# First attention: x in three steps behind the parts' write, NF4 matrix 0 in two pieces; routing by replaced maxima

## The chip, the core and the metric

The kernel runs on one core of a Trainium2 chip. The metric is the device time of one execution in microseconds, the median of several. The engines are PE (matmul), DVE (vector), ACT (scalar), POOL (GpSimd) and SP (which issues DMAs); each runs its own queue in order and waits on semaphores.

## What is computed

Four layers on x of 16 batches, each 128 rows by 512 columns, each adding its result to x:

```python
x = x + xattn0(layernorm(x), ctx)   # 8 heads, window of 64 keys either side, over 512 columns
x = x + ffn0(layernorm(x))          # three NF4 round-tripped matrices, 1408 x 512
x = x + xattn1(layernorm(x), ctx)   # 16 heads, int8-rounded projections
x = x + moe(layernorm(x))           # 32 experts, top 6, and a shared one
```

The NF4 round trip takes, for each block of 64 weights, the largest magnitude, and rounds the block to 16 levels scaled by it. The routing:

```python
scores = sqrt(softplus(h @ gate_w.T))
_, topk_idx = top_k(scores + bias, 6)
topk_w = scores[topk_idx]; topk_w = topk_w / sum(topk_w) * 1.5
```

Each expert then has a list of at most 192 of its tokens; its gated product of them is weighted and added to the output's rows.

## The kernel before

Each layer is a phase with a barrier behind it. Order inside a phase is the order in which each engine's code is written; there is no scheduler.

**First attention** (`phase_layer0_attention`). x stays in SBUF (`x_sb`, 16 batches of 128 x 512). A batch i goes through: a normalised x (`xn`), q and k products, which are split in three bf16 parts (`qk_parts`: first part on ACT, L364; residual on DVE, L746; second part on ACT, L368; third on DVE, L751), a write of the parts to memory by SP in two halves g (`dr_parts`, L246), and loads of them as stacks for the matmuls (`q_stack`, `k_stack`, L254, six per half). Two buffers of parts are there, but the tile `qk_parts` is one: ACT's first part of batch 1 waits for batch 0's write. From the stacks PE makes score maxima (`ps_max`, L504) that DVE masks and reduces (`take_max`, L776, 8 per half with two operations each); these are turned, split, written and read back as two more rows of the q stack. A loop over the 16 batches (`body`) does the scores, exps and products of one batch, and the parts of the batch after next, with work on the NF4 matrices between.

What is done ahead of the loop is the place of the change. SP loads x batches 0 and 1, then 2 and 3. POOL, when batches 0 and 1 are there, asks for NF4 matrix 0 (`load_nf(0)`, tile `nf_w`, L308) and at once for x in steps of 4 batches (`load_x`, L223). Later it writes the block maxima `sc1` ("absmax") to memory and reads them in another layout (`gather_maxima`), carries the first row maxima, waits for the second stack's half and asks for NF4 matrices 1 and 2. DVE does statistics for the first `DVE_ROWS` batches (L995, L997), the parts of batches 0 and 1, then the block maxima of the whole matrix 0 in one reduce (L884, 128 x 5632), and then all `take_max`. ACT sums the other batches' rows (L414), subtracts the mean and sums squares (L419), takes one root, and enters the loop with `norm_x(2)` (L373), which needs DVE's `row_scale(1)`.

The loop's first batch has four folds of matrices 1 and 2 (`magnitudes` on ACT, L408), each waiting for its matrix and for a count of block-maxima steps, `s_am`.

**Routing and experts** (`phase_layer1_moe`). PE works through the shared expert in four groups (`shared_gate` L2325, `shared_up` L2333, `shared_down` L2342), three of them ahead of the experts. DVE makes the scores (softplus in 11 chained steps), takes the 8 largest of each token (`max`, L2607), finds their indices (`max_index`, L2610), casts them, and builds `mask` by comparing a row of expert numbers with each of the six indices and summing (L2618, L2620). `maskb` is its bf16 copy (L2621), from which PE counts the earlier tokens of each expert (`count_earlier`, L2349, L2351), between `shared_up(1)` and `shared_down(0)`. One-hot rows (L2555) and 64 matmuls (L2309) make the lists; DVE reads them in `list_done` (L2572 to L2584: `gidx` and `gpair` with steps 1 to 3 of `s_lst`, `sidx` and `gw` with steps 4 and 5). POOL's `gather` copies an expert's indices to `gst`, and for every second expert those of a pair to `gsp`, and issues indirect DMAs (L2227, L2232). PE turns the gathered rows (`turn`, L2365, L2367), and does gate and up products (`up`, L2380, L2386) and the down product (L2399, L2402) of 32 experts.

## Time and profile before

| | us |
|---|---|
| median of 3 runs | 1510.12 (1509.73 to 1510.61) |
| the profiled execution | 1510.67 |
| its span (first to last instruction) | 1508.9 |
| PE busy | 1363.9 (90%) |
| DVE busy | 1014.1 (67%) |
| ACT busy | 788.5 (52%) |
| POOL busy | 225.0 (15%) |
| mean granted PE clock | 0.958 of full |

Times in rows are microseconds from the span's start. A timeline row has start, duration, engine, line, operation, the tile written and the tiles read, and in brackets how long the engine had stood before it and what ended that. The duration of a merged row (x8) is from the first start to the last end. A busy share says nothing about the end of the program unless the engine is the one for which the others wait in that stretch.

### The profile page before, as it was taken

How to read it: one execution, taken by the hardware profiler on the slowest of the kernel's cores; microseconds unless marked ns; L12 is line 12 of the kernel's file. 1: busy time of each engine (PE TensorE's matmuls, PEld its weight loads, DVE VectorE, ACT ScalarE, POOL GpSimd, SP SyncE). 2: the span in 40 equal slices, each digit the busy share in tenths (PEclk: the TensorE clock that was granted, in tenths of full speed). 3: DMA queues.
4: the chain of work that ended last, by engine and by line, in shares of the span. 5: the costliest groups of instructions: out<-in, count | busy, mean ns of one | idle time of the engine just before them, and what ended most of it. 6: DMA issues, size and time to landing. Idle time of an engine off the chain costs nothing. (4 is left out here: it accounts for less than half of the span.)

```text
span 1508.9 us, 28680 instructions
## 1 busy us (share of the span) xinstructions
PE 1363.9 (90%) x8666; PEld 820.7 (54%) x8666; DVE 1014.1 (67%) x3255; ACT 788.5 (52%) x1796; POOL 225.0 (15%) x263
## 2 busy tenths in 40 slices
PE   2778999999998799999979999998698999999995
PEld 1345555555554444444455555664343877777772
DVE  6889999999986545546456788877488644555101
ACT  4777888888878533332257666676320233333320
POOL 1100000000000000000021010000011355555543
PEclk6699999999999899999999999998699999999998
DMA  8434343433430300000010000000513488888973
GB/s 262 128 93 102 78 118 93 112 99 95 110 79 9 126 1 0 0 0 0 1 43 15 15 15 14 14 2 1 214 75 109 154 254 255 255 251 255 261 182 49
DMA packets 62647, 148.53 MB, mean 98 GB/s; under 512 B 10730, under 2 KB 27800, under 8 KB 58350
## 3 DMA queue, kind: packets, MB, share of 16 engines
q1 hardware_dynamic: 48718, 113.64, 24.7%
q0 software_dynamic: 13856, 33.98, 9.9%
q8 instruction: 38, 0.62, 0.2%
q14 instruction: 35, 0.29, 0.1%
HBM read 112.16 MB, written 35.39 MB: 98 GB/s over the span
## 5 line engine op out<-in xcount | busy, mean ns | idle before, releaser
L776 DVE CUSTOM_DVE_ANT_0 masked_scores<-ps_max,band_mask 128x192 bf16<-128x192 f32 (+1 forms) x512 | 177.7, 385 | 18.3 <-PE ps_max L504 11.7
L386 ACT ACTIVATE probs_t<-ps_sc 128x448 f32<-128x448 f32 x256 | 138.9, 543 | 79.0 <-PE ps_sc L524 76.2
L1211 PE MATMUL f_ps<-f_xt,w_t 128*128 (+1 forms) x704 | 158.5, 379 | 4.9 <-DVE f_xt L1156 2.4
L380 ACT ACTIVATE nf_above<-nf_scaled,nf_sign_at 128x512 f16<-128x512 bf16 x231 | 161.4, 715 | 0.0
L2681 DVE TENSOR_TENSOR d_inter<-d_silu_g,d_su 128x384 f32<-128x384 f32 x32 | 17.7, 555 | 160.1 <-PE d_su L2386 154.9
L1801 ACT ACTIVATE c_probs<-c_s,c_negmax 128x128 f32<-128x128 f32 x256 | 90.5, 365 | 65.7 <-DVE c_negmax L1886 65.3
L504 PE MATMUL ps_max<-k_stack,q_stack 96*128 96x192 bf16 (+1 forms) x512 | 96.3, 272 | 29.0 <-DVE row_max L776 17.7
L1211 PEld LDWEIGHTS f_ps<-f_xt,w_t 128*128 128x128 bf16 x704 | 68.8, 98 | 87.5 <-issue 4.5
L2245 POOL DMA_INDIRECT out<-d_h,d_scatter_now x64 | 97.0, 1515 | 103.9 <-DMA out<-d_h,d_scatter_now 86.2
L2555 DVE TENSOR_SCALAR d_onehot<-d_slot_no,d_pos 128x192 bf16<-128x192 bf16 x512 | 102.0, 293 | 0.3 <-PE d_lb L2309 0.3
L504 PEld LDWEIGHTS ps_max<-k_stack,q_stack 96*128 96x128 bf16 x512 | 46.3, 101 | 100.8 <-issue 53.3
L2380 PE MATMUL d_su<-d_h,d_wgu 128*128 128x192 f32 x512 | 94.2, 339 | 1.4 <-DVE d_h L2668 1.0
L519 PE MATMUL ps_sc<-band_mask,identb 128*128 128x448 bf16 x256 | 92.6, 362 | 2.0 <-ACT probs_t L386 2.0
L524 PE MATMUL ps_sc<-q_stack,k_stack 98*128 98x192 bf16 (+1 forms) x512 | 92.8, 263 | 0.0
L2380 PEld LDWEIGHTS d_su<-d_h,d_wgu 128*128 128x128 f32 x512 | 84.7, 194 | 9.7 <-issue 9.7
L2386 PE MATMUL d_su<-d_h,d_wgu 128*128 128x192 f32 x512 | 88.5, 326 | 0.0
L2386 PEld LDWEIGHTS d_su<-d_h,d_wgu 128*128 128x128 f32 x512 | 84.3, 190 | 0.0
L1223 PE MATMUL f_ps<-w_t,f_hparts 128*128 128x512 bf16 x352 | 83.1, 379 | 0.6 <-DVE f_hparts L1363 0.6
L1360 DVE SCALAR_TENSOR_TENSOR f_h<-f_ps,f_h_scale,f_silu 128x512 f32<-128x512 f32 x44 | 33.0, 750 | 74.9 <-PE f_ps L1211 69.6
L570 PE MATMUL ps_nf<-nf_above,nf_half_step 128*128 128x512 f16 x231 | 76.4, 383 | 0.0
L1886 DVE TENSOR_REDUCE c_negmax<-c_s 128x4 f32<-128x512 f32 x64 | 44.1, 688 | 48.1 <-PE c_s L1603 47.3
L1274 ACT ACTIVATE f_hparts<-f_h 128x512 f16<-128x512 f32 x44 | 27.7, 629 | 83.9 <-DVE f_h L1360 83.9
(338 smaller groups left out, 2775.5 us busy)
## 6 DMA issues: line engine op xcount, KB each, us to landing
d_wgu<-in_ex_gu SPq DMA_DIRECT2D x32, 1024.0 KB, 5.8
d_wdown<-in_ex_d SPq DMA_DIRECT2D x32, 512.0 KB, 5.8
dr_parts<-qk_parts SPq DMA_DIRECT2D x32, 384.0 KB, 4.8
q_stack<-dr_parts SPq DMA_DIRECT2D x32, 192.0 KB, 2.7
k_stack<-dr_parts SPq DMA_DIRECT2D x32, 192.0 KB, 3.3
out<-x_sb SPq DMA_DIRECT2D x17, 256.0 KB, 2.0
nf_w<-in_nf_w POOLq DMA_DIRECT2D x3, 1408.0 KB, 9.9
q_stack<-dr_parts SPq DMA_DIRECT2D x32, 128.0 KB, 2.4
```

What stands on the lines that cost most here:

```text
L380: act.activation(above[:, g, k, :], lvl[:, g, :], ACT.Sign, bias=cut[:, k - NDV:k - NDV + 1]).then_inc(s_sg, 1)
L386: act.activation(pt[:, c, :], SP[c % 2][:].rearrange("p a w -> p (a w)")[:, a:z], ACT.Exp, scale=D0 ** -0.5).then_inc(s_e, 1)
L504: mm = pe.matmul(m[:, k, off:off + hi - lo], qst[0:96, b, h, qt * P:qt * P + P], kst[0:96, b, h, lo:hi], start=True, stop=True)
L519: pe.matmul(s[:].rearrange("p a w -> p (a w)")[:, a:z], identb[:], mask[:].rearrange("p a w -> p (a w)")[:, a:z], start=True, stop=False)
L524: mm = pe.matmul(s[:, k, off:off + hi - lo], kst[0:98, b, h, kt * P:(kt + 1) * P], qst[0:98, b, h, lo:hi], start=False, stop=(k == 1))
L776: op = dve.tensor_tensor_reduce(masked[:, c % 2, k, off:off + hi - lo], M[c % 2][:, k, off:off + hi - lo], mask[:, k, off:off + hi - lo], ...
L1211: mm = pe.matmul(bank[:], w12[:, m, kt, ft * P:(ft + 1) * P], xt[:, q, kt, bass.ds(g * N, N)], start=(kt == 0 and q == 0), stop=(kt == KT ...
L1801: op = act.activation(pr[:, ot % 2, j, :], SB[ot % 2][:, j, :], ACT.Exp, bias=nm[:, ot % 2, j:j + 1], accum_out=sm[:, bb, 4 * ot + j:4 * o ...
L2245: pool.indirect_dma_start(out, bass.IndirectOffsetOnAxis(ap=sst[rows_of[a], par, a:a + 1], axis=0), yo[a][:, par, :], None, compute_op=ALU ...
L2380: mm = pe.matmul(GP[:, it, :], wg[:, par, t, it * P:(it + 1) * P], xt[:, par, t, :], start=(t == 0), stop=(t == KT - 1))
L2386: mm = pe.matmul(UP[:, it, :], wg[:, par, t, FI + it * P:FI + (it + 1) * P], xt[:, par, t, :], start=(t == 0), stop=(t == KT - 1))
L2555: op = dve.tensor_scalar(oh[:, half, tl, jj, :], ios[:], pos[:, half * HT + tl, bass.ds(4 * q + jj, 1)], None, ALU.is_equal)
```

## The change

In the first attention:
- POOL loads NF4 matrix 0 in two pieces (6 and 5 of its 11 row tiles), then x batches 4 to 7; then it waits for both halves of batch 0's parts write and asks for batches 8 to 11; then it waits until the first half of batch 0's stacks has landed (`s_ld[0]` at 96) and asks for batches 12 to 15.
- DVE scans the pieces one by one, ahead of batch 1's residuals, with the statistics of batches 4 and 5 between. `DVE_ROWS` goes from 4 to 6, so ACT has 10 batches to sum, not 12; ACT's root for DVE's batches stands behind the second parts of batch 1.
- The counts of `s_am` go up by one.

In the routing:
- The top 8 are kept, with the last two places overwritten by a number that occurs only in two added columns; `match_replace` puts another number in the place of each of the six, and one comparison with the original gives `maskb`. The index search, its cast, the six comparisons, five sums and the cast of the mask are gone. DVE waits for POOL's constants ahead of the replacements and not behind `gated(0)`.
- POOL's `gather` of experts 0 to 3 uses `gidx` and `gpair` directly, and waits for step 3 of `s_lst` instead of 5.

```diff
-    DVE_ROWS = 4
+    DVE_ROWS = 6
+    HALF_AT = [0, 6, FT]
...
             pool.wait_ge(s_x[0], 16)
-            load_nf(0)
-            for k in range(2, len(X_AT) - 1):
-                load_x(pool, k)
-            pool.wait_ge(s_am, 1)
+            for k in range(2):
+                load_nf_half(k)
+            load_x(pool, 2)
+            for g in range(2):
+                pool.wait_ge(s_pw[0][g], 16)
+            load_x(pool, 3)
+            pool.wait_ge(s_ld[0], 96)
+            load_x(pool, 4)
+            pool.wait_ge(s_am, 2)
             gather_maxima(0, 1)
...
-            root(2, DVE_ROWS)
             for k in range(2):
                 first_part(1, 1, k)
             for k in range(2):
                 second_part(1, k)
+            root(2, DVE_ROWS)
...
             v_copy(0, 0)
+
+            def first_block_max(k):
+                dve.wait_ge(s_wn0[k], 16)
+                lo, hi = HALF_AT[k] * D, HALF_AT[k + 1] * D
+                dve.tensor_reduce(sc1[:, lo // BLK:hi // BLK], blocked(wn[:, lo:hi]), AX.X, ALU.max,
+                                  apply_absolute_value=True).then_inc(s_am, 1)
+
+            first_block_max(0)
+            row_stats(4, DVE_ROWS)
+            first_block_max(1)
             resid_part(1, 0)
...
-                pool.wait_ge(s_lst, 5 * q + 5)
-                if not isinstance(e, int) or e >= 4:
+                here = isinstance(e, int) and e < 4
+                pool.wait_ge(s_lst, 5 * q + (3 if here else 5))
+                if here:
+                    at, at_pair = gidx[:, e:e + 1], gpair[:, e // 2:e // 2 + 1]
+                else:
+                    at, at_pair = gst[:, buf, 0:1], gsp[:, buf // 2, 0:1]
                     pool.wait_ge(s_xt, e - 3)
...
             for b in range(NB):
-                op = dve.max(top[:, b, :], val[:, b, :])
+                op = dve.max(top[:, b, :], val[:, b, 0:NE])
             chain(op)
+            chain(dve.memset(top[:, :, TOPK:8], UNUSED))
+            dve.wait_ge(s_k, 7)
             for b in range(NB):
-                op = dve.max_index(topi[:, b, :], top[:, b, :], val[:, b, :])
+                op = dve.match_replace(left[:, b, :], top[:, b, :], val[:, b, :], TAKEN)
             chain(op)
-            chain(dve.tensor_copy(topf[:], topi[:]))
             gated(0)
-            dve.wait_ge(s_k, 7)
...
-            for k in range(TOPK):
-                dst = mask if k == 0 else a
...
-            chain(dve.tensor_copy(maskb[:], mask[:]))
+            chain(dve.tensor_tensor(maskb[:], left[:, :, 0:NE], em[:], ALU.not_equal))
             assert n[0] == MASKED, n[0]
             gated(1)
```

How the instructions stand on the engines. DVE behind the third parts and the v copy of batch 0, before; the names behind "waits" are semaphores (`a_nf4_in0` is the matrix's arrival, `a_part3` and `a_part1` the parts, `a_smax` PE's maxima):

```order
31 L746 SCALAR_TENSOR_TENSOR qk_resid<-ps_g,bias,qk_parts 128x512 [waits a_part1] x2
32 L751 TENSOR_TENSOR qk_parts<-qk_resid,qk_parts 128x512 [waits a_part2] x2
33 L762 TENSOR_TENSOR v_ones<-ps_g,bv_row 128x32x16 [waits a_v_proj]
34 L746 SCALAR_TENSOR_TENSOR qk_resid<-ps_g,bias,qk_parts 128x512 [waits a_part3,a_part1] x2
35 L751 TENSOR_TENSOR qk_parts<-qk_resid,qk_parts 128x512 [waits a_part2] x2
36 L884 TENSOR_REDUCE absmax<-nf_w 128x88 [waits a_nf4_in0]
37 L776 ISA masked_scores,row_max<-ps_max,band_mask 128x192 [waits a_smax]
```

The same place with the change (`a_xin2` is the arrival of x batches 4 to 7):

```order
33 L776 TENSOR_TENSOR v_ones<-ps_g,bv_row 128x32x16 [waits a_v_proj]
34 L845 TENSOR_REDUCE absmax<-nf_w 128x48 [waits a_nf4_in00]
35 L1017 BN_STATS stats<-x_sb 128x6 [waits a_xin2]
36 L1019 BN_AGGR mv<-stats 128x2 [waits a_bn]
37 L1017 BN_STATS stats<-x_sb 128x6 [waits a_xin2]
38 L1019 BN_AGGR mv<-stats 128x2 [waits a_bn]
39 L845 TENSOR_REDUCE absmax<-nf_w 128x40 [waits a_nf4_in01]
40 L760 SCALAR_TENSOR_TENSOR qk_resid<-ps_g,bias,qk_parts 128x512 [waits a_part3,a_part1] x2
41 L765 TENSOR_TENSOR qk_parts<-qk_resid,qk_parts 128x512 [waits a_part2] x2
42 L790 ISA masked_scores,row_max<-ps_max,band_mask 128x192 [waits a_smax]
```

The scan of the matrix moved from behind batch 1's residuals to ahead of them, in two pieces with statistics between.

POOL's DMAs at the start, before:

```order
14 L308 DMA nf_w<-in_nf_w 128x11x512 [waits a_xin0]
15 L223 DMA x_sb<-in_x 128x4x512 x3
16 L313 DMA dr_sc<-absmax 128x11x8 [waits a_block_max]
17 L316 DMA sc_blocks<-dr_sc 88x128 [waits a_sc_wr]
18 L334 DMA dr_max<-max_parts 16x2x128 [waits a_max_parts]
```

And with the change:

```order
14 L317 DMA nf_w<-in_nf_w 128x6x512 [waits a_xin0]
15 L317 DMA nf_w<-in_nf_w 128x5x512
16 L225 DMA x_sb<-in_x 128x4x512
17 L225 DMA x_sb<-in_x 128x4x512 [waits a_parts_wr01,a_parts_wr00]
18 L225 DMA x_sb<-in_x 128x4x512 [waits a_stack_g0]
19 L322 DMA dr_sc<-absmax 128x11x8 [waits a_block_max]
20 L325 DMA sc_blocks<-dr_sc 88x128 [waits a_sc_wr]
```

Two of the three x transfers now have a wait of their own, and the write of the block maxima is queued behind both.

POOL in the expert phase, from the first list values to the gathers of experts 0 to 2, before:

```order
57 L2213 COPY d_quad_vals<-d_slot_vals 128x384 x2
58 L2220 COPY d_gather_now<-d_gather_at 128x1
59 L2223 COPY d_gather_pair_now<-d_gather_pair_at 128x1
60 L2227 DMA d_h<-dr_h,d_gather_now 128x512
61 L2232 DMA d_h<-dr_h,d_gather_pair_now 128x512
```

And with the change:

```order
58 L2234 COPY d_quad_vals<-d_slot_vals 128x384 x2
59 L2252 DMA d_h<-dr_h,d_gather_at 128x512
60 L2258 DMA d_h<-dr_h,d_gather_pair_at 128x512
61 L2252 DMA d_h<-dr_h,d_gather_at 128x512 x2
62 L2258 DMA d_h<-dr_h,d_gather_pair_at 128x512
```

The copies of the indices are gone there.

## Rows read from the trace of the kernel before

**Rows 1.** Windows: stretch, length, busy time (instructions) of each engine, clock, DMA share, GB/s

```profile
100.00:300.00 200.00, 186.12 (x1450) 109.00 (x1453) 190.11 (x767) 160.06 (x290) 2.65 (x3) 0.99 0.40 100
...
1200.00:1460.00 260.00, 259.69 (x1792) 205.86 (x1791) 108.21 (x471) 80.95 (x178) 140.27 (x168) 1.00 0.86 249
```

**Rows 2.** Timeline of all engines over the first 48 us: start, us, engine, instruction

```profile
6.21 2.40 POOL L223 DMA_DIRECT2D x_sb<-in_x  x3
...
23.78 1.28 SPq L254 DMA_DIRECT2D q_stack<-dr_parts  x3
25.09 1.27 ACT L364 ACTIVATE qk_parts<-ps_g,bias 128x512 bf16<-128x512 f32 x2 [11.51 <-DMA dr_parts<-qk_parts]
...
25.81 1.41 DVE L746 SCALAR_TENSOR_TENSOR qk_resid<-ps_g,bias,qk_parts 128x512 f32<-128x512 f32 x2 [11.09 <-ACT qk_parts L364]
...
28.52 6.01 DVE L884 TENSOR_REDUCE absmax<-nf_w 128x88 bf16<-128x5632 bf16 x1
...
29.58 0.91 PE L504 MATMUL ps_max<-k_stack,q_stack 96*128 96x192 bf16 x4 [11.02 <-DMA k_stack<-dr_parts]
...
34.45 0.35 DVE L776 CUSTOM_DVE_ANT_0 masked_scores<-ps_max,band_mask 128x192 bf16<-128x192 f32 x1
...
44.95 1.90 POOL L308 DMA_DIRECT2D nf_w<-in_nf_w  x2
...
47.59 0.81 ACT L373 ACTIVATE xn<-x_sb,neg_mean_rstd,rstd 128x512 f32<-128x512 f32 x1 [3.19 <-DVE neg_mean_rstd L731]
```

**Rows 3.** DMAs by tile, issued 6.1 to 14.6 us; last, x_sb's landing times

```profile
x_sb<-in_x POOLq DMA_DIRECT2D x1, 1024.0 KB, 11.7
...
dr_parts<-qk_parts SPq DMA_DIRECT2D x1, 384.0 KB, 9.5
...
DMA to landing us min/median/max: 3.8/11.7/16.2
```

**Rows 4.** Windows, the stretch of the parts' write

```profile
15.00:20.00 5.00, 3.56 (x4) 0.95 (x4) 0.00 (x0) 0.00 (x0) 0.00 (x0) 0.50 1.02 393
```

**Rows 5.** Instruction groups, first 48 us: shapes, count, busy us, mean ns, idle before

```profile
L419 ACT ACTIVATE unread<-x_sb,neg_mean 128x512 bf16<-128x512 f32 x12 | 8.5, 707 | 0.0
L414 ACT ACTIVATE unread<-x_sb 128x512 bf16<-128x512 f32 x12 | 7.3, 612 | 0.0
...
L995 DVE BATCH_NORM_STATS2 stats<-x_sb 128x6 f32<-128x512 f32 x4 | 2.7, 678 | 1.3 <-DMA x_sb<-in_x 1.3
```

**Rows 6.** Instructions on the routing's tiles: duration in ns (min/median/max), first and last start

```profile
L2610 DVE FIND_INDEX8 d_top_idx<-d_top,d_select x16: 181/183/185, 1107.1 to 1109.5; 128x8 uint32<-128x32 f32 x16
...
L2620 DVE TENSOR_TENSOR d_mask<-d_mask,d_tmp x5: 691/693/693, 1114.1 to 1120.0; 128x512 f32<-128x512 f32 x5
```

**Rows 7.** Timeline of PE, from the routing to expert 1

```profile
1121.26 0.38 PE L2349 MATMUL d_lb<-d_mask_b,d_earlier 128*128 128x512 bf16 x1 [0.47 <-DVE d_mask_b L2621]
...
1166.38 0.44 PE L2365 MATMUL d_sg<-ident,d_h 128*128 128x128 f32 x1 [5.46 <-issue]
...
1169.37 5.46 PE L2380 MATMUL d_su<-d_h,d_wgu 128*128 128x192 f32 x16 [1.05 <-DVE d_h L2668]
...
1181.34 2.87 PE L2380 MATMUL d_su<-d_h,d_wgu 128*128 128x192 f32 x16
```

**Rows 8.** Timelines of DVE and POOL at the first list and gather

```profile
1156.12 0.35 DVE L2578 CAST d_gather_pair_at<-d_list_token 64x2 uint32<-64x2 f32 x2
...
1158.71 1.06 POOL L2227 DMA_INDIRECT d_h<-dr_h,d_gather_now  x1 [0.74 <-POOL d_gather_pair_now L2223]
```

**Rows 9.** Landing of the 16 pair gathers (line 2232), in us; the first is the slowest

```profile
DMA to landing us min/median/max: 3.5/4.1/6.2
```

**Rows 10.** Windows of 1 us at two clock falls, and PE's timeline ahead of the first

```profile
57.34 1.13 PE L493 MATMUL ps_g<-w_in,xn 128*128 128x128 f32 x8 [2.56 <-DVE qk_resid L746]
...
58.00:59.00 1.00, 1.00 (x9) 0.74 (x8) 0.90 (x3) 0.38 (x1) 0.00 (x0) 0.77 0.64 238
...
1164.00:1165.00 1.00, 0.00 (x0) 0.00 (x0) 0.00 (x0) 0.00 (x0) 0.98 (x1) 0.73 0.98 356
```

65 lines of the change are left out of this document (33 added, 32 removed).

## The prediction

> **What bounds the kernel now.** I read three views in this order: the busy time by stretches, the timeline of all engines over the first 48 us, and the timelines of PE, DVE and POOL around the routing. The stretches show where a shift is kept: between 100 and 300 us DVE is busy 190 of 200 us and PE 186, and in the expert loop PE is busy 259.69 of 260 us [rows 1]. Nothing there waits for a fixed time, so a microsecond gained ahead of the first loop, or ahead of expert 0, is kept to the end; one gained inside DVE where PE is full is not. The reader should look for places at which PE stands.
>
> There are two. In the first 48 us PE does little: the q and k parts of the first batch are written to memory and read back as stacks; ACT waits 11.51 us for that write (to 25.09), the first stack matmul runs at 29.58, DVE takes the first maximum only at 34.45, because it scans NF4 matrix 0 from 28.52 for 6.01 us, and the loop proper begins with ACT's first xn at 47.59 [rows 2]. The second is behind the routing: PE turns expert 0's rows only at 1166.38, having stood 5.46 us, since 1160.92 [rows 7].
>
> **Loads of x, part by part.** Before, POOL asks at once for NF4 matrix 0 and 12 rows of x; the last three x transfers are 1 MB each [rows 2, 3]. The write of the parts landed 9.5 us after its issue, at 23.8 [rows 2, 3], while the DMA moved 393 GB/s [rows 4]. Two of the three x transfers (2.1 MB) now stand behind this write: 2.1 MB at 393 GB/s is 5.3 us, so the first half of the write lands near 18.6 and the second near 19.7 (before 25.0, ACT going on at 25.09).
>
> DVE is free at 14.72 (25.81 less its 11.09 of idle time [rows 2]). It now scans 48 of 88 block columns there (6.01 x 48/88 = 3.28 us, to 18.0), waits for the first x step (issued 6.2, landed 11.7 us later, 17.9 [rows 2, 3]; I take 18.4, its issue being a little later), does two rows of statistics (2 x (0.68 + 0.18) less their overlap, 1.7 [rows 5]; to 20.1), and scans the other 40 columns (2.73, to 22.8). Queued behind these are the residuals of batch 1, which could start near 20.5: they wait 2.3 us, and ACT's second parts and SP's second write with them. Before, from the first residual at 25.81 [rows 2] to the last third part were 2.8 us; so DVE is done at 25.6 and SP writes the second parts there (before, near 29.3). The stacks of batch 0 took 29.5 - 23.8 = 5.8 us from first issue to matmul [rows 2]: from 18.6 this is 24.4 alone, and up to 26.5 where the 1 MB asked for at 20 us shares the DMA (1 MB at 393 GB/s is 2.7). So the first maximum is taken near 26.2, not 34.45. From there to the end of the second group and the small steps behind it was 13.1 us (34.45 to 47.5 [rows 2]); DVE would be ready at 39.3.
>
> But ACT is the later one now. Its first batch's parts end at 24.9, the root over 4 rows at 25.2. It sums rows 6 to 11 at 0.615 us each (0.612 [rows 5]) to 28.8. Rows 12 to 15 are asked for when the first stack has landed (25.5), and land behind one 1 MB read and beside the second write (1.84 MB at 393 GB/s = 4.7 us, and some 1.3 of start): 31.5. Then 4 x 0.615 = 2.5, 0.2 for the mean, 10 squares of 0.707 = 7.1 [rows 5], 0.3 for the root: 41.8. So xn starts at 41.9 instead of 47.59: **5.7 us gained**, and not the 8 us that DVE alone would give. Bounds: the last x step at 28.8 leaves DVE the later one, 8.3 gained; the last x step at 34.5, 2.7 gained. I take the middle since the two amounts of data are known. POOL's other steps move too: behind the x wait come the block maxima's write, their read, the first row maxima and both big NF4 loads. Before, the NF4 loads ended that chain at 44.95, 2.6 us ahead of xn [rows 2]; now the maxima's write is asked for near 27 and, if it lands behind x at 33, the NF4 loads go out at 39, 2.9 us ahead of xn. That they stay hidden rests on this margin; each us beyond it would hold ACT's first fold.
>
> A page of the Trainium skill speaks to this step, DMA: Bandwidth & Descriptors, Queues, rings and completion order: an engine takes turns between queue rows, packet by packet. By it the write would not have waited for all of the loads; the rows have it landing only at 23.8, so I let the bytes decide. With equal turns alone the write would land near 20 and the gain be about 1 us smaller.
>
> **Routing.** Removed on DVE: a cast of the indices, six comparisons and five sums of 0.69 us [rows 6], and the cast of the mask; added: one comparison that writes the mask, one tiny memset, and 16 replacements in the place of 16 index searches. The searches cost 0.18 us each with the load ahead [rows 6]; a replacement is not in the trace. If equal, the mask is ready 8.7 us earlier, at about 1112.4. PE, however, reaches its use of the mask after the second shared product at 1120.8; it waits 0.47 us there [rows 7]. So **0.47 us is all that PE gets**, and DVE's saving turns into a wait for PE, as the second gating stands behind it. The cover is 8.4 us: a replacement may cost up to 0.5 us more than a search before anything is lost, and a replacement as fast as nothing gains no more than 0.47. The softplus values now stand 34 apart, not 32; even at 0.3 us more on each of their seven operations they lie under this cover. DVE's wait for POOL's seven constants stands 1 to 4 us earlier than before, 11 us or more behind their issue at the phase's start, and costs nothing.
>
> **Gathers.** For experts 0 to 3 POOL no longer copies the indices and goes on at the third list step, not the fifth. The third ends at 1156.47 [rows 8]; the first gather started at 1158.71 [rows 8], its pair at 1160.1 (the turns at 1166.38 less the 6.2 below). Now they start at 1156.1 and 1157.5 (0.47 of it from above), 2.6 us earlier. PE waits for the pair: it landed after 6.2 us, against a median of 4.1 [rows 9]. At 6.2 it lands at 1163.7, at 4.1 at 1161.6; writes of output rows run beside it, so I take 5.0: 1162.5, **3.9 us earlier** (2.7 to 4.8).
>
> **The clock behind it.** In the standing time the granted clock falls, 0.73 of full in the slice from 1164 and 1.2 GHz from then; the first gate product takes 5.46 us, expert 1's at full clock 2.87 [rows 7, 10]. The eight turns, 1.9 us from 1166.38, shrink by the same ratio to 1.0; at 1162.5 to 1163.5 they fall ahead of that moment: 0.9 us more. The gate product would start at 1164.6. Elsewhere PE stood 2.56 us before 57.34, worked on, and the clock still fell in the slice from 58 [rows 10]; here it would stand 2.0 us, turn rows and stand 1.1 us again. So I leave the gate product at the slow clock. Sum here: 3.9 + 0.9 = **4.8 us**, 0.47 included.
>
> Against this last step the Trainium skill has a rule (TensorE: Matmul & The Clock Gate, Part 4: PE-mode transpose): transposes do not count as TensorE activity in the same way. By it the turns would not hold the clock up, which is the side that I chose; if they do hold it, the second rival below is what comes.
>
> **Sum.** 5.7 + 4.8 = 10.5 us. The profiled execution took 1510.67 us (span 1508.9), the median of the runs is 1510.12, 0.55 below it. From the median: 1510.1 - 10.5 = 1499.6.
>
> **Rivals.**
> First, the early write does not land early: the matrix and the first x step still stand ahead of it, and it lands at 23.8 as before. Then only the moved scan helps: DVE takes the first maximum at 30.3, but the last x step is asked for at 29.6 and lands at 35.1, and ACT reaches xn at 45.3: 2.3 gained, 1510.1 - 2.3 - 4.8 = 1503.0. For it: the write's bytes are in small pieces, and slow among large ones. Against: the DMA fell idle as soon as it had landed.
> Second, the clock stays up at expert 0: the gate product takes 2.8 instead of 5.46, 2.7 us more: 1496.9. For it: a standing time of 2.0 us instead of 5.46 [rows 7]. Against: the fall near 58 us [rows 10].
> Third, slower: the last x step, held by two waits on POOL, lands as late after its issue as the slowest x transfer did (16.2 us [rows 3]), at 42; ACT's four sums, ten squares and the root then end at 52.5, 4.9 later than now. With the gather at its lower bound, 2.7 gained, this gives 1512.3. It decides from 13.5 us between issue and landing. Against it: those 16.2 us had 3.5 MB ahead, not 1.8.
>
> **How the numbers follow.** The forecast 0.56, the first rival 0.16, the second 0.20, the third 0.04, something else 0.04. The low end is the second rival with the last x step early (5.7 to 8.1 gained): 1494.5; the high end the first rival with the gather at its lower bound: 1505.5. A measurement of this kernel tells 0.2% (3 us) from no change. Faster by more than that: 0.92; within it: 0.05; slower: 0.03.
>
> **What would show it.** The parts' write lands near 19; DVE's two scans stand ahead of the second residuals; the first maximum near 26; xn near 42, with ACT idle little ahead of it and the last x step near 31.5. In the routing PE's wait for the mask is gone and DVE idles for the second up product; the first gather starts 8.3 us earlier than before (5.7 and 2.6), near 1150.4, PE standing 2 us instead of 5.5, and the first gate product at about 5.4. The prediction is wrong if xn follows DVE and not ACT, if the NF4 fold waits for its load, if a replacement costs over 0.7 us, or if the pair still lands 6 us after its issue.

## The result and the profile after

The changed kernel takes 1505.57 us, the median of 12 runs (1502.87 to 1510.19); the kernel before took 1508.72 beside it (12 runs, 1505.79 to 1513.22). The ratio is 0.9974, 95% interval 0.9962 to 0.9987: about 3.9 us faster by the ratio (3.2 by the two medians), where 10.5 were forecast, and a hair above the high end of the range, 1505.5. The same program was timed three more times later (once as the padded form below, which was built into the same program), beside other runs of before: ratios 0.9953 [0.9938, 0.9968], 0.9947 [0.9928, 0.9966] and 0.9965 [0.995, 0.998]. So the gain is 4 to 8 us, and one measurement of it is uncertain by about 2.

The profiled execution took 1503.06 us, its span is 1501.3: 7.6 us less than in the execution of before. Rows of the first 48 us, from the timeline of all engines:

```profile
14.47 1.33 SPq L248 DMA_DIRECT2D dr_parts<-qk_parts  x2
...
14.88 3.34 DVE L845 TENSOR_REDUCE absmax<-nf_w 128x48 bf16<-128x3072 bf16 x1
...
18.67 1.28 SPq L256 DMA_DIRECT2D q_stack<-dr_parts  x3
...
19.75 2.79 DVE L845 TENSOR_REDUCE absmax<-nf_w 128x40 bf16<-128x2560 bf16 x1
...
20.21 1.26 ACT L378 ACTIVATE qk_parts<-ps_g,bias 128x512 bf16<-128x512 f32 x2 [6.57 <-DMA dr_parts<-qk_parts]
20.65 0.76 POOL L225 DMA_DIRECT2D x_sb<-in_x  x1 [12.78 <-DMA dr_parts<-qk_parts]
...
24.73 0.75 POOL L225 DMA_DIRECT2D x_sb<-in_x  x1 [3.32 <-DMA k_stack<-dr_parts]
...
25.22 0.36 DVE L790 CUSTOM_DVE_ANT_0 masked_scores<-ps_max,band_mask 128x192 bf16<-128x192 f32 x1
...
35.80 0.63 ACT L428 ACTIVATE unread<-x_sb 128x512 bf16<-128x512 f32 x1 [4.58 <-DMA x_sb<-in_x]
...
37.42 0.60 POOL L325 DMA_DIRECT2D sc_blocks<-dr_sc  x1 [10.86 <-DMA dr_sc<-absmax]
...
46.03 0.80 ACT L387 ACTIVATE xn<-x_sb,neg_mean_rstd,rstd 128x512 f32<-128x512 f32 x1
```

Up to 25 us everything stands where the prediction put it: the parts' write lands at 18.6, the scans lie in DVE's idle time, the first maximum is taken at 25.22 (before 34.45 [rows 2]). Then ACT stands 4.58 us for the last step of x, which lands at 35.80, 11.1 us after its issue. xn comes at 46.03, only 1.6 us earlier than before. The busy time by stretches, and the DMA's share by queue, between the issue and the landing:

```profile
24.70:35.80 11.10, 7.46 (x29) 2.25 (x27) 9.73 (x55) 3.79 (x14) 1.82 (x2) 0.50 1.07 267
```

```profile
DMA packets 1298, 2.96 MB, mean 267 GB/s; under 512 B 176, under 2 KB 712, under 8 KB 1297
## 3 DMA queue, kind: packets, MB, share of 16 engines
q1 hardware_dynamic: 823, 1.32, 61.7%
q0 software_dynamic: 474, 1.64, 45.0%
```

The DMA engines are as full as in [rows 4] (1.07 against 1.02; the shares of packets add up and can pass 1), but move 267 GB/s, not 393. The queue of the stacks and parts (q1) used 61.7% of the engines' time in these 11.1 us for 1.32 MB, which is 5.2 us for each MB; the queue of x (q0) 3.0 us. In the five microseconds of [rows 4] x had the engines nearly alone:

```profile
DMA packets 599, 1.97 MB, mean 393 GB/s; under 512 B 23, under 2 KB 151, under 8 KB 599
## 3 DMA queue, kind: packets, MB, share of 16 engines
q0 software_dynamic: 471, 1.84, 94.9%
```

In the changed kernel the last step of x did not move from the moment at which it was asked for, 24.73. The two queues from 27.5 to 29.0 us, and from 29.0 to 34.1 us:

```profile
q1 hardware_dynamic: 141, 0.38, 109.3%
q0 software_dynamic: 7, 0.00, 0.4%
```

```profile
q0 software_dynamic: 318, 1.07, 62.0%
q1 hardware_dynamic: 363, 0.43, 41.5%
```

The third step ends before 27.5, then the queue of x stands, and the 1.07 MB from 29.0 on are the last step. So its 11.1 us are 4.3 us to its first packet, 5.1 us of moving, and 1.7 us until ACT goes on.

Routing and gather of the changed kernel, from the instructions on the replaced maxima's tile and the timelines of PE and POOL:

```profile
L2638 DVE MATCH_REPLACE8 d_select_left<-d_top,d_select x16: 177/178/182, 1106.2 to 1108.6; 128x34 f32<-128x34 f32 x16
L2641 DVE TENSOR_TENSOR d_mask_b<-d_select_left,d_select x1: 686/686/686, 1110.7 to 1110.7; 128x512 bf16<-128x512 f32 x1
```

```profile
1119.24 0.38 PE L2375 MATMUL d_lb<-d_mask_b,d_earlier 128*128 128x512 bf16 x1
...
1161.73 0.30 PE L2391 MATMUL d_sg<-ident,d_h 128*128 128x128 f32 x1 [2.83 <-issue]
...
1164.43 5.03 PE L2406 MATMUL d_su<-d_h,d_wgu 128*128 128x192 f32 x16 [1.05 <-DVE d_h L2688]
...
1175.96 2.87 PE L2406 MATMUL d_su<-d_h,d_wgu 128*128 128x192 f32 x16
```

```profile
1155.35 1.07 POOL L2252 DMA_INDIRECT d_h<-dr_h,d_gather_at  x1 [4.53 <-DVE d_scatter_at L2608]
1156.72 0.97 POOL L2258 DMA_INDIRECT d_h<-dr_h,d_gather_pair_at  x1 [0.30 <-issue]
```

The mask is there 7.9 us before PE uses it, and PE's 0.47 us of [rows 7] are gone. PE stands 2.83 us for the pair, not 5.46. The clock falls while it turns the rows, and the first gate product is still slow:

```profile
1161.00:1162.00 1.00, 0.27 (x3) 0.30 (x4) 0.06 (x1) 0.00 (x0) 0.53 (x1) 1.00 1.00 379
1162.00:1163.00 1.00, 1.00 (x8) 0.97 (x6) 0.00 (x0) 0.00 (x0) 0.00 (x0) 0.52 1.01 361
```

The shared expert's first product, from which I count to expert 1's gate product (at 1175.96 here, at 1181.34 before [rows 7]); before's first:

```profile
1093.08 7.11 PE L2325 MATMUL d_sg<-d_h_t,d_sgu 128*128 128x512 f32 x16 [1.03 <-PEq L2044]
```

```profile
1091.69 7.11 PE L2351 MATMUL d_sg<-d_h_t,d_sgu 128*128 128x512 f32 x16 [1.03 <-PEq L2066]
```

That makes 4.0 us by expert 1 (88.3 us before, 84.3 now), and 1.6 at xn. Three things were not in the prediction. At the last residual of the first attention the changed kernel is 0.8 us later than before, although it began earlier; DVE's rows, before's first:

```profile
494.21 0.75 DVE L810 SCALAR_TENSOR_TENSOR x_sb<-ps_g,bias,x_sb 128x512 f32<-128x512 f32 x1 [2.17 <-PE ps_g L560]
```

```profile
495.05 0.75 DVE L824 SCALAR_TENSOR_TENSOR x_sb<-ps_g,bias,x_sb 128x512 f32<-128x512 f32 x1 [2.17 <-PE ps_g L574]
```

Between this residual and the shared expert's first product both kernels have the same code, and yet the changed one took 596.6 us and the one before 598.9; over the eleven traces of the table at the end it takes 596.6 to 600.5, so these 2.2 us are spread of equal code. And at the very end it is 2.2 us shorter: from POOL's last instruction to the span's end it is 14.9 us before (1494.01 to 1508.9) and 12.7 after:

```profile
1488.64 1.54 POOL L2298 DMA_INDIRECT out<-x_sb,d_last_row  x1 [0.30 <-issue]
```

So the 7.6 us between the two spans are 4.0 + 2.2 + 2.2 less 0.8. The difference at the end shows in the DMA of the kernel before between 1499 us and its end: two packets, 0.02 MB, of a queue that loads instructions, 9 of the 40 slices (2.2 us) apart. The changed kernel has none of them behind its last data. The rows are before's:

```profile
GB/s 99 0 0 0 0 0 0 33 0 0 0 0 0 0 0 0 33 0 0 0 0 0 0 0 0 0 0 0 0 0 0 0 0 0 0 0 0 0 0 0
...
q0 software_dynamic: 18, 0.02, 1.4%
q14 instruction: 2, 0.02, 0.6%
```

### The profile page after: what moved, and what is told of

Its sections match the earlier page's. It is cut to its first block and busy times, and to the rows that moved or that the text cites. A ratio compares the mean times of both kernels' runs of the same rounds, so it can differ in the third digit from the quotient of the medians.

```text
span 1501.3 us, 28634 instructions
## 1 busy us (share of the span) xinstructions
PE 1361.7 (91%) x8666; PEld 817.9 (54%) x8666; DVE 1007.6 (67%) x3249; ACT 785.9 (52%) x1788; POOL 224.5 (15%) x258
## 5 line engine op out<-in xcount | busy, mean ns | idle before, releaser
L518 PE MATMUL ps_max<-k_stack,q_stack 96*128 96x192 bf16 (+1 forms) x512 | 96.2, 272 | 22.5 <-DVE row_max L790 13.8
L2412 PEld LDWEIGHTS d_su<-d_h,d_wgu 128*128 128x128 f32 x512 | 84.1, 190 | 0.0
L1908 DVE TENSOR_REDUCE c_negmax<-c_s 128x4 f32<-128x512 f32 x64 | 44.1, 688 | 47.5 <-PE c_s L1625 46.6
```

The costliest lines, as they stand in the source:

```text
L518: mm = pe.matmul(m[:, k, off:off + hi - lo], qst[0:96, b, h, qt * P:qt * P + P], kst[0:96, b, h, lo:hi], start=True, stop=True)
L2412: mm = pe.matmul(UP[:, it, :], wg[:, par, t, FI + it * P:FI + (it + 1) * P], xt[:, par, t, :], start=(t == 0), stop=(t == KT - 1))
```

## The experiments

### Each half alone

Theories: the whole gain comes from routing and gather, and the first attention keeps nothing (A), or both halves give something, and chance hides it (B). Three kernels: the one before with the new routing and gather; with the new first attention alone; and with the new gather alone, of which this is a part:

```diff
-                pool.wait_ge(s_lst, 5 * q + 5)
+                here = isinstance(e, int) and e < 4
+                pool.wait_ge(s_lst, 5 * q + (3 if here else 5))
...
```

> The kernel before with the routing and gather of the change; first attention as before. Theory A (the gain that was measured, 3.9 us, comes from the routing and the gather, the first attention keeps nothing): 3.3 to 4.5 us faster than before, ratio 0.9975; PE's wait for the mask (0.47 us) gone, PE stands about 2.8 us ahead of expert 0's turns and not 5.46. Theory B (both halves give something and the chance of where clock falls lie hides it): 1 to 3 us faster.

> The kernel before with the first attention of the change; routing and gather as before. Theory A: within 1 us of before; ACT's first xn near 46.0 (1.6 us earlier), and the gain lost by the loop's third batch, behind the second block scales. Theory B: 1.5 us or more faster, since the 1.6 us at the loop's entry are kept on the mean of several executions and the loss seen in one trace was chance.

> The kernel before with the direct gather indices for experts 0 to 3 alone; index search, comparisons and sums in the routing as before. If the gather is what counts: 3 to 4 us faster, 0.5 us less than with the new routing. If the shorter mask chain counts more than the 0.47 us that PE waits: under 2.5 us faster, the rest being the routing's.

Measured: routing and gather 1501.62 (ratio 0.9953 [0.9939, 0.9967]), the attention half 1508.14 (1.0001 [0.999, 1.0012]), the gather alone 1503.23 (0.9964 [0.9952, 0.9976]). The attention half gains nothing that its interval shows, as theory A has it, though its xn came at 47.49 and not near 46.0. The other half gains 7.1 us: 2.3 more than the prediction's 4.8, and more than either theory allowed. The gather alone gains 5.4, also more than expected. And the new masks with the old gather:

> The kernel before with the new routing masks alone; experts 0 to 3 are gathered through the copied index columns as before. Theory A (each half of the routing and gather change has its own gain): the mask is ready earlier by the removed VectorE operations, TensorE's wait for it (0.47 us in the trace before) is gone, the first gather is issued 0.5 to 1.2 us earlier than before relative to the start of the shared expert, and the time is 0.5 to 1.5 us below before; the end of the program (from the issue of the last indirect DMA to the end of the span) stays at 14.6 to 14.9 us, as in the two traces with the old gather, and the 'instruction' queue brings two packets after 1499 us as there. Theory B (the whole gain at the program's end comes with any earlier list): that stretch shrinks to 11.9 to 12.7 us as in the traces with the direct gather, and the time is 3 us below before.

Measured 1506.69, ratio 0.9986 [0.9971, 1.0001]: 2 us, where 0.5 to 1.5 were expected and the interval allows none. Here the end takes 14.6 us with its two instruction packets, and with the new gather alone 12.2 without them, so the shorter end came with the gather.

### The end of the program

The direct gather makes GpSimd's program shorter: 311 instructions before and with the masks alone, 300 after. (The profile's page, which leaves some kinds out, has 263 and 258.) Theory A: the end is shorter because less code has to be loaded there; B: for another reason. First try:

```diff
             scatter(NE - 1, 1, False)
+            for _ in range(24):
+                pool.nop(nofuse=True)
             pool.wait_ge(s_kv, 5)
```

> The changed kernel with 24 no-operations more on GpSimd, put where it has scattered the last expert and would wait over 3 us anyway. Theory A (the 2.2 to 3.0 us that the program's end is shorter come from GpSimd's program being short enough not to fetch two more pieces of code there): the end from the last indirect DMA's issue grows from 12.7 us to 14.5 to 15.0, two packets of 8 KB on the instruction queue are back after it, and the time is 2 to 3 us above the changed kernel's. Theory B (the end is shorter for another reason, such as fewer semaphores in use): the end stays at 11.9 to 12.7 us and the time is that of the changed kernel within 1 us.

This tells nothing of the theories: the no-operations left no instruction in the built program, so that it was the changed kernel again (1501.52, its end 12.2 us). With real instructions:

```diff
             pool.wait_ge(s_kv, 5)
+            for k in range(16):
+                pool.memset(pad[:, k:k + 1], 0.0)
             pool.wait_ge(s_sc, 32 * NE)
```

> The changed kernel with 16 tiny settings of an unused tile more on GpSimd, behind the last expert's scatter, where it waits for VectorE anyway (the no-operations of the earlier try had left no instruction in the program: it had 300 GpSimd instructions with and without them; now it has 315, where the kernel before has 311). Theory A (the program's end is shorter because GpSimd's program no longer needs two more pieces of code there): the two packets on the instruction queue are back, the stretch from the last indirect DMA's issue to the end of the span grows from 12.0 to 12.7 us to 14.5 to 15.0, and the time is 2 to 3 us above the changed kernel's. Theory B (another reason): the end stays at 12.0 to 12.7 us, the time within 1 us.

Measured 1503.74 (ratio 0.9959 [0.9943, 0.9975]); the end takes 14.5 us from the last DMA, and the packets are back in the last 9 us:

```profile
1477.84 0.19 POOL L2296 MEMSET d_pad<- 128x1 f32 x1
...
1488.72 1.54 POOL L2301 DMA_INDIRECT out<-x_sb,d_last_row  x1 [0.30 <-issue]
```

```profile
q14 instruction: 2, 0.02, 0.4%
```

The added instructions themselves are over at 1478, in a wait of 5 us for DVE. In 19 traces there is no exception: with 311 to 315 GpSimd instructions the end takes 14.5 to 14.9 us and has the two packets (five traces: before twice, the attention half, the masks, this one), with 298 to 300 it takes 11.7 to 12.8 and has none (fourteen). By the page's counts these are 263 to 274 and 257 or 258. The means of the end differ by 2.6 us. So added instructions alone bring the packets and the longer end back, and theory A stands in the traces. The medians do not show it: 1503.74 lies among the four of the changed kernel (1501.52 to 1505.57), not 2 to 3 us above them.

### The order of x's steps

Theory A: the last step of x comes late because it is asked for late; B: the transfers ahead of the loop fill the DMA engines, in whatever order. (What each expectation calls A and B stands in it.) First the last step right behind the third, 4 us earlier:

```diff
             load_x(pool, 3)
-            pool.wait_ge(s_ld[0], 96)
             load_x(pool, 4)
```

> The changed kernel with the last x step asked for right behind the third, without its wait for the first half of the stacks. If the last x step's late landing (35.8) is what holds ACT's xn at 46.0: it lands near 31, ACT's xn comes at 42 to 43, 3 us earlier, while the first stack matmul comes up to 2.7 us later (24.6 to 27). If POOL's chain (block maxima's write behind x, first row maxima back at 46.3) holds the loop as much: PE's first scores stay at 45 or later and the time stays within 1 us of the changed kernel.

Measured 1502.47 (0.9962 [0.9945, 0.9979]). The last step was asked for at 20.9 together with the third and landed at 36.9, where near 31 was expected; xn came at 47.15, no earlier. Its time is that of the changed kernel.

> The changed kernel unchanged, for a second trace of it beside the other runs. Theory A (what it loses between the first attention's start and its last batch is the spread of equal code): the stretch from xn to the last residual of the first attention comes out 1 to 3 us shorter than in its first trace (446 to 448 us for 449.0), and the ratio to before is 0.995 to 0.997, as of the kernel with the new routing and gather alone. Theory B (the new first attention costs something in the loop): that stretch is again 449 us, the residual of batch 1 again at 149.7, and the ratio 0.997 to 0.998. In either case the last step of x lands 10 to 12 us after its issue, and the end of the program shows no instruction packets after the last indirect DMA's data.

The changed kernel again: 1502.46. The stretch from xn to the last residual is 446.0 us in this trace and 449.0 in the first. The last step was asked for at 28.0 here, not at 24.7, and landed 8.6 us later; in the first 3.7 of them x's queue moved one packet, while the other had the engines full (844 packets, 1.08 MB, 104.1%).

The last step left out, and batches 12 to 15 filled by GpSimd instead (this kernel and the next compute something else for these batches than the reference):

```diff
             load_x(pool, 2)
+            lo, hi = X_AT[4:6]
+            pool.memset(x[:, lo:hi, :], 1.0).then_inc(s_x[4], 16)
...
-            load_x(pool, 4)
```

> The changed kernel without the last step of x: batches 12 to 15 are set to one on GpSimd while it is idle, and not loaded, so 1 MB less is moved ahead of the loop and what is computed for these batches is not the reference's. Theory A (the transfers as a whole, not their order, bound the entry into the loop): the write of the block maxima (issued at 25.5 us) lands 5 to 7 us after its issue in place of 11.7, the second stacks are asked for at 32 to 34 us in place of 37.3, xn comes at 40 to 43 us in place of 46.0, and the first exponential at 42 to 45 in place of 48.1. Theory B (TensorE and VectorE or their semaphores bound it): xn comes earlier but the first exponential stays within 1 us of 48.1. Of what the entry gains the end should keep all (time 3 to 6 us below the changed kernel) by theory A; if the loop gives it back, less than 1 us.

Measured 1502.98, xn at 46.83: no gain, but no clean test either. The filling, 1.86 us on POOL, held up DVE's work beside it, two normalizations that take 1.07 us in the changed kernel:

```profile
7.01 3.20 DVE L754 TENSOR_SCALAR xn<-x_sb,mv,rstd 128x512 f32<-128x512 f32 x2
```

```profile
7.62 1.86 POOL L341 MEMSET x_sb<- 128x2048 f32 x1
```

All that follows was 2.2 us later (the parts' write asked for at 16.67, not 14.47). So once more, with ACT filling them in its idle time:

```diff
+            for k in range(4):
+                act.activation(x[:, 12 + k, :], x[:, k, :], ACT.Copy).then_inc(s_x[4], 4)
             for k in range(2):
                 first_part(1, 1, k)
```

> The changed kernel without the last step of x once more: batches 12 to 15 are copied on ScalarE from batches 0 to 3 in its idle 6.6 us, since setting them on GpSimd had delayed VectorE's and TensorE's first parts by 2.2 us; what is computed for these batches is not the reference's. Theory A (1 MB less ahead of the loop brings the entry forward): the step of x that is left lands 7 to 9 us after its issue, the block maxima's write lands 6 to 8 us after its issue in place of 11.7, xn comes at 40 to 42 us. Theory B (the small pieces of the stacks and parts fill the DMA engines whether x is there or not, and the block maxima's write goes last): the write still takes over 9 us, the first exponential comes at 46 to 48.

Measured 1498.12, ratio 0.993 [0.9904, 0.9956], 3.4 to 7.5 us below the changed kernel's medians:

```profile
43.29 0.80 ACT L385 ACTIVATE xn<-x_sb,neg_mean_rstd,rstd 128x512 f32<-128x512 f32 x1
```

xn comes 2.7 us and the last residual (489.03) 3.6 us before the earliest of the six traces with this attention (46.03 and 492.59). So in this trace an entry that is really earlier is kept, as the prediction had it. xn is still later than the 40 to 42 us expected for 1 MB less, and the block maxima's write still took 10.3 us (22.75 to 33.04), as theory B of the expectation said; the first exponential, at 45.40, came earlier than B allowed.

Then the second batch's write, the transfer next to the last step, held back until that has landed:

```diff
+                if i == 1:
+                    sp.wait_ge(s_x[4], 16)
                 write_parts(i, i)
...
-            pool.wait_ge(s_ld[0], 192)
             load_nf(1)
```

> The changed kernel, with the second batch's parts written (and its stacks read) only after the last step of x has landed, and NF4 matrix 1 asked for without waiting for those stacks. Theory A (what holds the last step of x at 11 us is the parts' write and the stacks' small pieces queued beside it): the last step lands 5 to 7 us after its issue, ScalarE's squares end 4 us earlier (xn at 42 to 43 in place of 46 to 48), the block maxima's write takes 5 to 7 us in place of 10 to 12, and the time is 3 to 5 us below the changed kernel's, as with x's last step left out (1498.1). Theory B (it is slow by itself behind the third step, or GpSimd's chain holds the entry anyway): the last step still takes over 9 us, xn within 1 us of 46 to 47, the time within 1 us of the changed kernel's.

> As the first of these, with the last step of x asked for right behind the third, so that both run beside the first stacks' reads. Theory A (DMA work in total counts, once the second batch's is out of the way): the last step lands by 30 to 32 us in place of 36.9, xn at 42 to 44, the time 3 to 5 us below the changed kernel's. Theory B (the first stacks' reads are slowed by both steps, and VectorE's maxima with them): xn over 45.

Measured 1507.26 (0.9984 [0.9973, 0.9996]) and, with the last step asked for right behind the third as well, 1507.66 (0.9983 [0.9971, 0.9995]): no gain at the entry and 3 us lost behind it. The wait for the second stacks ahead of matrix 1 is gone in both. ACT's rows of the first:

```profile
35.98 0.63 ACT L429 ACTIVATE unread<-x_sb 128x512 bf16<-128x512 f32 x1 [1.10 <-DMA x_sb<-in_x]
...
55.92 2.55 ACT L423 ACTIVATE nf_fold<-nf_w 128x2816 bf16<-128x2816 bf16 x1 [4.36 <-DMA nf_w<-in_nf_w]
```

The last step lands at 35.98 without any of the second write beside it (11.4 us after its issue), within the 35.8 to 38.6 of the changed kernel, so that write alone is not what holds it. The third step, asked for at 20.8, landed only at 32.3 there, against 28.7 in the changed kernel's first trace; but over five traces of that program it landed at 28.0 to 33.1, so one trace does not tell a gain or loss of 2 us. At the end the engines were not full any more:

```profile
34.00:36.00 2.00, 1.29 (x5) 0.26 (x4) 1.84 (x11) 0.90 (x5) 0.00 (x0) 0.50 0.15 54
```

The last 2 us ahead of the landing went by at a DMA share of 0.15 and 54 GB/s, 0.11 MB. With both steps asked for at once the last landed at 35.86, xn at 46.10, as theory B of the expectation had it. And what was held back now runs beside NF4 matrix 1, which ACT needs at 51.5: it waits 4.36 us.

### The early scan without the steps

```diff
-            load_x(pool, 2)
-            for g in range(2):
-                pool.wait_ge(s_pw[0][g], 16)
-            load_x(pool, 3)
-            pool.wait_ge(s_ld[0], 96)
-            load_x(pool, 4)
+            for k in range(2, 5):
+                load_x(pool, k)
```

> The changed kernel with x asked for all at once, as before; the early scan of NF4 matrix 0, the row sums moved to VectorE, the routing and the gather stay. Theory A (work moved from ScalarE to VectorE's idle time pays, the order of the transfers does not): ScalarE starts its sums at 25 as before with 10 batches in place of 12 to do, xn comes at 44 to 45.5 us, and the time is 1 to 2 us below the changed kernel's. Theory B (xn waits for the block maxima's round trip or for VectorE instead): xn within 1 us of 47, the time that of the changed kernel within 1 us.

Measured 1501.14, ratio 0.9946 [0.9925, 0.9966]. xn comes at 44.44, earlier than in any trace of the changed kernel, but the fourth exponential does not: 54.44, in the changed kernel's first trace 54.28. The lead is lost at the third exponential, which waits 1.12 us for PE; behind it the magnitudes of NF4 matrix 1 wait 0.23 us for their load:

```profile
44.44 0.81 ACT L383 ACTIVATE xn<-x_sb,neg_mean_rstd,rstd 128x512 f32<-128x512 f32 x1 [3.58 <-DVE neg_mean_rstd L741]
...
50.64 0.54 ACT L396 ACTIVATE probs_t<-ps_sc 128x448 f32<-128x448 f32 x1 [1.12 <-PE ps_sc L534]
51.41 2.55 ACT L418 ACTIVATE nf_fold<-nf_w 128x2816 bf16<-128x2816 bf16 x1 [0.23 <-DMA nf_w<-in_nf_w]
...
54.44 0.54 ACT L396 ACTIVATE probs_t<-ps_sc 128x448 f32<-128x448 f32 x1
```

In the changed kernel's first trace the first three exponentials start at 48.14, 49.20 and 50.84; here at 46.56, 47.76 and 50.64. PE is busy all the time from 47 to 51 us in both, but at another clock. The changed kernel's first trace, then this one:

```profile
47.00:51.00 4.00, 4.00 (x17) 2.21 (x15) 2.37 (x13) 3.99 (x7) 0.00 (x0) 0.71 1.02 364
```

```profile
47.00:51.00 4.00, 4.00 (x11) 2.01 (x10) 3.17 (x18) 2.84 (x6) 0.00 (x0) 0.50 1.02 369
```

The granted clock rises to the full 2.4 GHz in the slice from 49 there and in the slice from 51 here, although the entry is 1.6 us earlier. So an earlier xn was spent on PE at 1.2 GHz.

Next, the second batch's transfers held back in this kernel until the first row maxima are in memory, which was a mistake that teaches something:

```diff
+                if i == 1:
+                    sp.wait_ge(s_mw0, 16)
                 write_parts(i, i)
...
-            pool.wait_ge(s_ld[0], 192)
```

> The kernel with the early scan and x asked for at once, with the second batch's parts written only after the first maxima are in DRAM, and NF4 matrix 1 asked for without waiting for the second stacks. Theory A (second-batch transfers beside the first maxima's round trip cost it 2 to 3 us): the write of the maxima takes 2 us in place of 4.6, the first block is ready 2 to 3 us earlier and the fourth exponential comes at 51 to 52.5 in place of 54.4; the time is 1 to 3 us below the same kernel without the hold (1501.1). Theory B: the fourth exponential within 0.7 us of 54.4 and the time within 1 us.

Measured 1515.3 (1.0035 [1.0023, 1.0048]), the first exponential at 61.0. PE asks for the second batch's stacks at 45, not at 80 as I had assumed, and everything behind them on its queue waits:

```profile
59.74 0.48 PE L515 MATMUL ps_max<-k_stack,q_stack 96*128 96x192 bf16 x2 [14.56 <-DMA k_stack<-dr_parts]
```

The write of the first row maxima did take less (38.56 to 40.49, without the hold 38.64 to 43.23), but this is all that theory A got.

Last, steps or none, side by side:

> The changed kernel unchanged, beside the kernel with x asked for at once. Theory A (the DMA engines' work ahead of the loop is the same in any order, so the staging of x is worth nothing): 1501 to 1506 us, within 2 us of the next one. Theory B (the staging of x is worth what the prediction gave it): 3 us or more below the next one. Of the two earlier measurements of this program, ratio 0.9974 and 0.9953 to before, it repeats the lower gain if 1505 to 1506, the higher if 1501 to 1503.

> The early scan with x asked for at once, again. Theory A: within 2 us of the changed kernel beside it (earlier 1501.1, ratio 0.9946), although xn comes 2 us earlier, since the fourth exponential waits for the magnitudes of NF4 matrix 1, whose load lands at 51 us in both. Theory B: 3 us or more above it.

Measured 1504.69 (12 runs) with the steps, 1502.73 (6 runs) without, ratios 0.9965 [0.995, 0.998] and 0.9951 [0.9932, 0.9971]. The steps are worth nothing measurable; theory B, 3 us or more for them, is out. xn is at 48.85 and 45.51. In the second kernel the third exponential again waits 1.12 us for PE, and the magnitudes of matrix 1 (at 52.31) do not wait for their load at all, so that the load, which the expectation named, is not what takes the lead away. The ratios of the kernel without the steps (0.9946 and 0.9951), of routing and gather alone (0.9953) and of the changed kernel (0.9947 to 0.9974) are not apart beyond their intervals.

### Spread of equal code

> The kernel before, unchanged, for a second trace. The stretch from xn to the last residual of the first attention, 446.6 us in its first trace, comes out between 445 and 448 (equal code of it gave 445.3, 445.4 and 447.4 in three other kernels); the end from the last indirect DMA's issue is 14.5 to 15.0 us with two instruction packets in it; the gate of expert 0 comes 76 to 77 us behind the start of the shared expert.

Measured 1506.47 once, span 1504.7. From xn to the last residual it took 444.6 us, where 445 to 448 was expected; over the five traces that have the old first attention, this stretch takes 444.6 to 447.4 us. Equal code differs there by 2.8 us, so the 2.4 us that separated the first two traces in this stretch need no cause in the change; the mean of the six traces with the new one is 446.9, of the five with the old 445.8.

## Why the prediction was right or wrong

Landmarks of the traces: start of xn, of the 16th exponential, and of the last residual (us), means with the extremes; then from the shared expert's first product to expert 1's gate product, and from the last DMA's issue to the end.

| | xn | exp. 16 | last residual | to expert 1 | end |
|---|---|---|---|---|---|
| before's form | 47.5 (46.9-47.8) | 84.7 (84.0-86.1) | 493.3 (492.1-495.1) | 87.9 (87.4-88.3) | 14.7 (14.5-14.9) |
| changed form | 47.4 (46.0-48.9) | 83.8 (82.2-84.7) | 494.3 (492.6-497.0) | 84.3 (84.0-84.4) | 12.1 (11.7-12.8) |
| forecast gain | 5.7 | 5.7 | 5.7 | 4.8 | 0 |
| found | 0.1 | 0.9 | -1.0 | 3.6 | 2.6 |

The first three columns have five traces with the old first attention and six with the new; the fourth has three with the old routing and gather and six with both new (eight more with both new give 82.6 to 86.1, the mean of all fourteen is 84.1); the fifth has five with the longer GpSimd program and fourteen with the shorter. The -1.0 at the last residual lies within the spread of equal code, 3 us there. Without it there are 3.6 + 2.6 = 6.2 us, with it 5.2, against 3.9 to 8.0 measured.

**Loads of x: wrong, and this is the step that failed.** The write's landing (18.6 forecast, 18.7 found), the scans (to 22.8; 22.5), the first maximum (26.2; 25.2) and the end of the maxima held. What failed is the landing of the last step of x, "1.84 MB at 393 GB/s = 4.7 us, and some 1.3 of start: 31.5". It lands at 35.8 to 38.6 in the five traces of this program and of its padded form, 8.6 to 12.6 us after its issue. Three things were wrong in that term. The start was not 1.3 us: in the five traces the last step's first packet came 3.7 to 4.4 us after it was asked for, while that of the third step came after 1.8 to 2.0. The rate was read where x ran alone; beside the stacks' pieces the full engines move 267 GB/s. And the bytes were short: 2.96 MB moved in those 11.1 us. x's queue moved 1.64 MB, 0.6 more than the last step, so much of the third was not done; the other moved 1.32, at least 0.5 more than the second write's 0.79: the second half of the first stacks, which I had left out. (My sentence names a 1 MB read ahead of the last step, but 1.84 MB is only the last step's own 1.05 and the write's 0.79.) 2.96 MB at 393 GB/s would be 7.5 us; 1.84 MB at 267 is 6.9; neither alone makes 11.1. The last step's own bytes were no surprise once they moved, 5.1 us against 4.7; the 4.3 us ahead of them and the 1.7 behind were. The bound that I gave, 34.5 at the latest, was too low for the same reason, and the first rival, near to the measured time, is not what happened: the early write did land early. Two slips are small beside this: from 31.5 on my own terms add up to 41.6, not 41.8, and the high end by its own terms is 1505.1, not 1505.5.

The x queue does not get the engines to itself because the other one is not done. The Trainium skill (DMA: Bandwidth & Descriptors, Queues, rings and completion order) says that an engine takes turns between its queue rows by the packet. That both queues had a part of the engines in one stretch, 61.7% and 45.0%, fits this but does not show turns, and in the 3.7 us behind the issue in the second trace there were none: 844 packets of the other queue, one of x's. I had used this rule for the write of the parts and not for x behind it, where it speaks against the change.

What is shown: in one trace, 1 MB less brings the entry forward by 3 to 4 us and is kept (xn 43.29); asking for it earlier, or keeping the second write away from it, brings nothing. That the sum of the transfers fills the stretch fits all but the two with the second write held back: there the engines ran empty in the last 2 us, and the landing was no earlier. What keeps the last step from starting, and what passes between its last packet and ACT, stays open.

**The stretch behind xn.** The prediction held that nothing waits between xn and the loop. Two things speak against it. Matrix 1 is asked for only after POOL's chain, at 43.36 in the first trace and not at 39, since the block maxima's write lands at 37.4 and not at 33. With xn at 42 ACT would have reached the magnitudes near 47.2 (5.2 us behind xn, as in the first trace) and the matrix would have landed near 50.8 (7.4 us after its issue): some 3.6 us of waiting, an estimate that no run tested. And in the kernel without the steps xn is 1.6 us before the first trace's, the fourth exponential 0.2 behind; there it was PE at 1.2 GHz that took the lead, 1.12 us of waiting at the third exponential, and the load only 0.23.

**Routing: right.** A replacement takes 0.178 us on 34 columns, hardly less than the search on 32, 0.183 [rows 6]; the mask is done at 1111.4 and PE gains its 0.47 us and no more; DVE then idles 4.68 and 2.69 us for the second up product.

**Gathers: right in kind, 0.6 us too good.** Between the third list step (1154.45) and the gather on POOL (1155.35) lie 0.9 us, which I had taken as zero: DVE's signal and POOL's way to an indirect DMA. The pair landed after 5.0 us, the chosen value.

**The clock: right in kind.** It fell in the turns, at 1162, so they gained 0.3 us (1.9 to 1.6), not 0.9, and the gate product stayed slow, at 5.0 to 5.5 us in all six traces of the fourth column's second row. By the Trainium skill (TensorE: Matmul & The Clock Gate, Part 4: PE-mode transpose) transposes do not count as busy time of TensorE in the same way; the slice at 0.52 with PE busy 1.00 agrees. The second rival, a gate product of 2.8 us, did not come, though 4.25 or 4.26 us was seen in three other traces.

**The end: unforeseen.** 2.6 us from GpSimd's code, which no term had.

**The third rival** (the last step 13.5 us late or more) came within 1 us of its point: 12.6 in one trace. Its chance of 0.04 looks small beside that, and the range rested on a landing at 34.5 at most.

**Luck.** The three later medians of the same program (1501.52 to 1504.69) lie inside the range. They would not have made the prediction right: 2.6 us of their gain come from the end, which no term had, and the 5.7 us of the first attention are in none of them.

## What to carry to other kernels

Before a load is moved behind another transfer, add up all bytes that are still to move when it is issued, reads that were asked for earlier included, and price each queue by the engines' share it takes, not by the rate of the best stretch. Add the time to its first packet as it is at full engines. Where the DMA share was 1 up to the deadline, another order brought nothing here; taking bytes away did. And look what the next step waits for, and at which clock PE runs behind it: an earlier xn was worth nothing where PE's clock or a load asked for by the same chain did not come earlier with it.

## What the runs showed of the hardware that I had not expected

- The length of an engine's program went with 2.6 us at the end of the trace: with 11 or more GpSimd instructions more, in one run all of them in a wait, there are two packets of the instruction queue (0.02 MB), 2.2 us apart, behind the last data.
- Beside POOL's 1.86 us of filling SBUF, two DVE operations took 3.20 us in place of 1.07.
- At a full DMA share the rate was 393 GB/s with x alone and 267 beside pieces of q, k and v; the small write of the block maxima (22 KB) took 9.3 to 15.2 us there, in place of 6.3.
- A 1 MB load that GpSimd asked for while another of its loads was in flight or the other queue filled the engines moved its first packet 3.7 to 4.4 us later; one asked for at a DMA share of 0.8 did after 1.8 to 2.0 us.
- The granted clock rose in the slice from 49 us in one kernel and in the slice from 51 in another that entered the same loop 1.6 us earlier.
